# A GNN step with residual and layer norm: weights and moving operands at different places within 256 bytes of SBUF

**Trace summary.** One profiled execution on the slowest core, in us unless ns is written; L12 is line 12 of the kernel. 1 busy time (PEld: TensorE's weight loads), 2 busy tenths in 40 slices (PEclk: granted clock), 3 DMA queues, 4 the chain that ended last, 5 costly groups with the idle time before them and its releaser, 6 DMA issues.

```text
span 409.7 us, 5182 instructions
## 1 busy us (share of the span) xinstructions
PE 401.8 (98%) x1781; PEld 331.4 (81%) x1781; DVE 257.3 (63%) x410; ACT 202.2 (49%) x247; POOL 15.0 (4%) x24
## 2 busy tenths in 40 slices
PE   7999999999999999999999999999999999999994
PEld 5888888888888888888888888888888888888883
DVE  3988776368563876619666296644866368663364
ACT  4875654456444554446443464435654355344122
POOL 1005300000000000000000000000000000000000
PEclk9999999999999999999999999999999999999998
DMA  7998685238543485435844268441864438641000
GB/s 268 392 412 317 213 282 176 104 117 315 160 156 105 164 294 174 154 102 175 288 132 154 95 224 262 154 154 51 289 206 156 142 100 289 201 154 51 2 26 26
DMA packets 23033, 74.12 MB, mean 181 GB/s; under 512 B 2608, under 2 KB 4016, under 8 KB 23024
## 3 DMA queue, kind: packets, MB, share of 16 engines
q1 hardware_dynamic: 21744, 71.51, 51.3%
q0 software_dynamic: 560, 1.84, 1.2%
q10 hardware_dynamic: 720, 0.66, 0.5%
HBM read 71.90 MB, written 2.10 MB: 181 GB/s over the span
## 4 chain that ended last, share of the span: by engine, by line
PE 96%; DMA 2%; DVE 1%; ACTq 0%; ACT 0%; issue 0%; DVEq 0%
PE acc L317 27%; PE acc L316 27%; PE acc L315 27%; PE mlp L343 2%; PE mlp L342 2%; PE mlp L341 2%; DMA x_in<-x 2%; PE merged L343 1%; PE merged L342 1%; PE merged L341 1%; PE turned L356 1%; PE acc L328 1%; PE acc L331 1%; PE acc L335 1%; PE spare L370 0%; ACTq L210 0%
## 5 line engine op out<-in xcount | busy, mean ns | idle before, releaser
L315 PE MATMUL acc<-a_hi,x_hi 128*128 128x512 f32 x496 | 193.6, 390 | 0.0
L317 PE MATMUL acc<-a_lo,x_hi 128*128 128x512 f32 x496 | 193.1, 389 | 0.0
L316 PE MATMUL acc<-a_hi,x_lo 128*128 128x512 f32 x496 | 193.0, 389 | 0.0
L602 DVE TENSOR_TENSOR a_lo<-a_in,a_hi 128x1024 fp32r<-128x1024 f32 x124 | 151.7, 1237 | 57.1 <-ACT a_hi L463 55.6
L463 ACT CAST a_hi<-a_in 128x1024 fp32r<-128x1024 f32 x124 | 128.0, 1049 | 30.6 <-DMA a_in<-adj_t 29.4
L317 PEld LDWEIGHTS acc<-a_lo,x_hi 128*128 128x128 f32 x496 | 93.1, 188 | 19.4
L316 PEld LDWEIGHTS acc<-a_hi,x_lo 128*128 128x128 f32 x496 | 93.1, 188 | 19.2
L315 PEld LDWEIGHTS acc<-a_hi,x_hi 128*128 128x128 f32 x496 | 93.1, 188 | 19.1
L483 ACT ACTIVATE h<-mlp,params_sb 128x512 f32<-128x512 f32 x44 | 30.4, 691 | 87.6 <-PE mlp L343 87.6
L607 DVE CAST h_hi<-h 128x512 fp32r<-128x512 f32 x59 | 25.1, 426 | 59.9 <-ACT h L483 52.9
L611 DVE TENSOR_TENSOR h_lo<-h,h_hi 128x512 fp32r<-128x512 f32 x59 | 40.9, 693 | 2.0
(11 more groups left out here) (78 smaller groups left out, 169.1 us busy)
## 6 DMA issues: line engine op xcount, KB each, us to landing
a_in<-adj_t SPq DMA_DIRECT2D x124, 512.0 KB, 4.0
a_in<-adj_t SPq DMA_DIRECT2D x8, 256.0 KB, 5.8
out<-normed POOLq DMA_DIRECT2D x7, 256.0 KB, 3.9
x_sb<-x SPq DMA_DIRECT2D x6, 256.0 KB, 5.9
x_in<-x SPq DMA_DIRECT2D x6, 256.0 KB, 5.7
w_in<-wts SPq DMA_DIRECT2D x1, 512.0 KB, 6.9
x_sb<-x ACTq DMA_DIRECT2D x2, 128.0 KB, 4.6
x_in<-x ACTq DMA_DIRECT2D x2, 128.0 KB, 5.3
```

Of the source, the lines that this page charges most:

```text
L315: nc.tensor.matmul(acc[b][:, :], xh, ah, start=(t == 0), stop=False)
L316: nc.tensor.matmul(acc[b][:, :], xl, ah, start=False, stop=False)
L317: last = nc.tensor.matmul(acc[b][:, :], xh, al, start=False, stop=(t == T - 1))
L602: nc.vector.tensor_tensor(a_lo[:, s, :], a_in[:, g % LOADS, :], a_hi[:, s, :].bitcast(F32), ALU.subtract).then_inc(a_lo_ready, 1)
```

**Starting point.**

| | before |
|---|---|
| time, median of 2 runs | 410.76 us (410.46 to 411.06) |
| the profiled execution's own time | 411.39 us |
| its span | 409.7 us |
| TensorE (PE) busy | 401.8 us, 98% |
| weight loads (PEld) busy | 331.4 us, 81% |
| VectorE (DVE) busy | 257.3 us, 63% |
| ScalarE (ACT) busy | 202.2 us, 49% |
| GpSimd (POOL) busy | 15.0 us, 4% |
| mean granted TensorE clock | 0.997 |
| DMA | 74.12 MB, 181 GB/s over the span |

**Reference program.**

```python
def _cxin_conv(x, a, eps, W, b):
    ax = a @ x
    h = ax + (1.0 + eps[0]) * ax
    for i in range(3):
        h = relu(h @ W[i].T + b[i])
    return h
out1 = _cxin_conv(x, adj, eps1, W1, b1)
out2 = _cxin_conv(x2, adj, eps2, W2, b2)
merged = concatenate((out1, out2), axis=1) @ Wm.T + bm
return layernorm(x + merged, axis=-1)
```

**Change tried.** Four tensors that hold weights of matmuls (`x_hi`, `x_lo`, `w_hi`, `w_lo`) are allocated behind the moving operands instead of among them, and three pads of 64, 128 and 192 bytes per partition stand between. Before, each operand up to `ident_r` starts at the same place within 256 bytes as its neighbours, since every size between them is a multiple of 256. After it, counted from the place of `a_hi`, `a_lo`, `h_hi` and `h_lo`, `x_hi` starts 64 bytes further within 256, `x_lo` 192, and `w_hi`, `w_lo`, `ident` and `ident_r` 128. No instruction is added or removed.

```diff
--- before.py
+++ after.py
@@ -31,6 +31,9 @@
 EPS = 1e-5
 NW = 2 * LAYERS + 2
 ROW_PAD = 480
+X_HI_PAD = 16
+X_LO_PAD = 32
+WEIGHT_PAD = 48
 STAGES = LAYERS + 1
 
 LAGS = [3] * GROUPS
@@ -87,14 +90,10 @@
         sb("row_start", [P, ROW_PAD])
         x1_sb = sb("x1_sb", [P, T * D])
         x2_in = sb("x2_in", [P, 2 * XCOLS])
-        x_hi = sb("x_hi", [P, 2, T * D], F32R)
-        x_lo = sb("x_lo", [P, 2, T * D], F32R)
         a_in = sb("a_in", [P, LOADS, GCOLS])
         a_hi = sb("a_hi", [P, RING, GCOLS], F32R)
         a_lo = sb("a_lo", [P, RING, GCOLS], F32R)
         w_in = sb("w_in", [P, NW, D])
-        w_hi = sb("w_hi", [P, NW, D], F32R)
-        w_lo = sb("w_lo", [P, NW, D], F32R)
         h = sb("h", [P, 2, COLS])
         h_hi = sb("h_hi", [P, 2, COLS], F32R)
         h_lo = sb("h_lo", [P, 2, COLS], F32R)
@@ -105,6 +104,13 @@
         y = sb("y", [P, COLS])
         normed = sb("normed", [P, COLS])
         zeros = sb("zeros", [P, COLS], F32R)
+        sb("x_hi_start", [P, X_HI_PAD])
+        x_hi = sb("x_hi", [P, 2, T * D], F32R)
+        sb("x_lo_start", [P, X_LO_PAD])
+        x_lo = sb("x_lo", [P, 2, T * D], F32R)
+        sb("weight_start", [P, WEIGHT_PAD])
+        w_hi = sb("w_hi", [P, NW, D], F32R)
+        w_lo = sb("w_lo", [P, NW, D], F32R)
         ident = sb("ident", [P, P])
         ident_r = sb("ident_r", [P, P], F32R)
         params_sb = sb("params_sb", [P, NPAR])
```

**Effect.** Run time went up by 2.2%.

| | before | after |
|---|---|---|
| time, median of 2 runs | 410.76 us (410.46 to 411.06) | 420.13 us (419.86 to 420.41) |
| span of the profiled execution | 409.7 us | 418.2 us |
| VectorE busy, ScalarE busy | 257.3 us, 202.2 us | 257.3 us, 202.1 us |
| distance of two matmul starts, over 18 of them near 200 us | 226.7 ns | 231.7 ns |

The change made the kernel slower: ratio 1.0224, 95% interval 1.0207 to 1.024, about 9.2 us.

The account below looks back on a forecast made before the run. The prediction took TensorE to bound the kernel. Of at most 1713 x 13.3 ns = 23 us of surplus it took two thirds, 15 us, so 411 - 15 = 396 us, range 389 to 412.

Parts of the forecast that it names:

- TensorE bounds the kernel: Whole kernel: 96% of the chain that ended last is TensorE, at full granted clock nearly throughout.
- the 13 ns beyond the columns' own cycles: Each 512-column matmul: starts 0.2267 us apart against 0.2133 us for its columns at 2.4 GHz; 23 us over 1713 matmuls.
- two thirds of them can go, 15 us: 512-column matmuls: displaced weights remove 15 us of at most 23 us, since some gap between matmuls will stay.
- the surplus: Time a matmul holds beyond its columns' cycles: about 13 ns at 512 columns, 11 ns at 256.
- fixed per matmul: Matmuls of 512 and 256 columns: about 13 and 11 ns over their columns' time, closer to fixed than proportional to columns.
- The main rival: Matmul stream: surplus belongs to matmul or weight load wherever they lie, nothing changes, 410.8 us; within 2% had chance 0.42.
- The way to slower: 512-column matmuls: new offsets make reads meet more often, 6.7 ns x 1713 = 11 us, 422 us; slower by over 2%: 0.12.
- half as much surplus again: Size assumed for the slower case: 6.7 ns more on each of 1713 matmuls of 512 columns, 11 us.

**Why the prediction was wrong.**

The main cause of the slower time is the offset between weights and moving operands within 256 bytes. With the new order of the tensors and no offsets, the kernel took 411.04 us beside 411.2 us for the kernel before; with the offsets it takes 420.13 us beside 410.76. By the time of a chunk, every matmul of 512 columns starts on the average 5.3 ns later behind the one ahead, and for the 1713 of them that makes 9.1 us, an estimate that covers the loss of about 9.2 us.

- That TensorE bounds the kernel, that no instruction changes, and that only the pace of 1713 matmuls can move the end: right. The chain is 98% TensorE after, VectorE and ScalarE are busy for 257.3 and 202.1 us as before, and the granted clock is 0.999 of full.
- That the 13 ns beyond the columns' own cycles come from weight reads that meet the moving operand's, and that two thirds of them can go, 15 us: this step failed. It took equal places for the collision. In blocks of matmuls on a tensor of zeros, put ahead of the kernel's own work, weights and moving operand at the same place within 256 bytes gave the shortest distance of all, 227.0 to 227.5 ns, and the other seven differences in steps of 32 bytes 229 to 234 ns. A weight load of a quarter the columns took 109 instead of 188 ns, and the matmuls were no closer for it (232.1 ns). At least 13 ns stayed with every 512-column matmul in every arrangement that was run; they were no reserve that a displacement opens.
- That the surplus is nearer to a fixed time per matmul than to a share of the columns: right, 13 ns at 256 and at 512 columns in such blocks. The prediction then went from "fixed per matmul" to "the weight load's", since that also comes once per matmul; nothing in the profile tied the two. The blocks with fewer weight columns rule out a cost that shrinks with the load; a fixed cost of each load stays possible, since no run left the loads out.
- The main rival, that the surplus belongs to the matmul or its load wherever they lie and the time stays at 410.8 us, was half right: the 13 ns stayed. But places do matter: 16 bytes already move such a block from 227 to 233.5 ns, in the direction that makes it longer.
- The way to slower was named, offsets that make the reads meet more often, with 6.7 ns a matmul and 422 us. Its size was near (5.3 ns, 420.13 us), but that is luck: half as much surplus again was worked out from no row. It was given a chance of 0.12 and lay outside the range of 389 to 412 us. That two reads meet is a picture; what is shown is that the relative place counts and the absolute one does not.

The trace of before had a hint that was not used. Of the 1371 distances between matmuls of 512 columns in its trace from 60 to 375 us, 1323 are 226 or 227 ns; after the change nearly all lie scattered from 225 to 242 ns. Behind four short transposes the stream of the kernel before took 231.7 ns a matmul for about six matmuls and only then went back to 226.7 ns. A pace without scatter can be a state in which weight loads and matmuls already run in step, which a displacement breaks again and again; the runs fit this reading but don't show it. What they do show is that a displaced load does more than cost a fee of its own. With `x_lo` alone displaced, one load in three of the main stream, the kernel took 417.45 us beside 411.0, about 6.4 us more, where the whole change cost about 9.2. A fee per displaced load (2 to 3 ns, by the blocks on zeros with all loads 192 bytes off) would have given about 412 us, an estimate.

The Trainium skill, SBUF — State Buffer, section "A bandwidth-pool intuition that's wrong (but worth ruling out)", gives TensorE's weight loads a second, independent read port. The trace does not agree in so far as the time goes: in the blocks on zeros, the place of the weights against the moving operand alone moved the pace from 227 to 234 ns, and the measurement decides. Whether it is the two reads that meet, no run shows.

**What to carry to other kernels.**

Where a stream of matmuls, each with its own weights, bounds a kernel, read the distance of the starts, not the mean duration, and look at whether it is constant. In fp32r with 128 weight columns and 512 moving columns, let weights and moving operands begin at the same place within 256 bytes; when a tensor is added or resized, keep its size a multiple of 256 bytes per partition, or pad it to one, since 16 bytes between the two moved a block on zeros from 227 to 233.5 ns a matmul. With 96 or fewer weight columns, or 448 or fewer moving columns, equal places gained 1.3 ns or less over places 128 bytes apart. A surplus in a row is a reserve only once a run has shown that something takes it away.

**What the runs showed of the hardware.**

- With 128 weight columns, all weights at one place within 256 bytes, the pace of 512-column fp32r matmuls goes by (weights' place - moving operand's place) modulo 256 bytes: 227 ns at 0, 229 to 230 at 192, 232 to 234 at the other multiples of 32, alike at four absolute places of the moving operand. With 96, 64 and 32 weight columns it was 230.4, 229.6 and 232.1 ns at 0 and 231.7, 229.6 and 230.8 at 128 bytes.
- The effect carries over from one matmul to the next: with one load in three displaced, by 128 or by 192 bytes, and with two in three by 64, the distance was 231.1 ns, against 227 with none and 229 to 234 with all displaced. With nothing displaced, the stream behind four transposes took about six matmuls at 231.7 ns before it was back at 226.7.
- It needs long moving operands: the cost was about 5 ns at 512 columns with 128 bytes of difference, 1 ns at 448 and 384, none at 320 and 256; the kernel's own 256-column matmuls took 0.1175 us before and after.
- Even at best a 512-column matmul took 13 ns more than one cycle of 2.4 GHz per column. The Trainium skill, TensorE: Matmul & The Clock Gate, section "Back-to-back issue gap", states N / 2.4 + 2.5 ns for an isolated gap. By that it would be 216 ns; no block of 512 columns here came under 226 ns on the average.
- Open: what the weight reads and the moving reads share, and what the 13 ns are, the matmul's own or a fixed cost of each weight load. Other data types, and differences that are no multiple of 16 bytes, were not tried.
